# Attention scores from masked fp32 q and k on four row groups instead of split bf16 stacks

**Profile.** How to read it: one execution, slowest core, us unless ns; L and a number is a source line. 1 busy time by engine, 2 the same in 40 slices (tenths; PEclk the granted TensorE clock), 3 DMA queues, 4 the chain that set the end, 5 groups by cost and what they waited for, 6 DMA issues and landing times.

```text
span 4120.6 us, 53725 instructions
## 1 busy us (share of the span) xinstructions
PE 3320.5 (81%) x16472; PEld 1735.2 (42%) x16472; DVE 2531.7 (61%) x5579; ACT 1717.0 (42%) x2723; POOL 685.7 (17%) x767
## 2 busy tenths in 40 slices
PE   7888888888899997788787887886787778678677
PEld 4343343433555555334343343363255236325423
DVE  6646666467222223666646666458947966985795
ACT  3434534455111121453435534435634643663462
POOL 2100111011000001011100111014412421441341
PEclk8898888988899998899899898988997999899899
DMA  2000000000200001000000000110000000000000
GB/s 85 6 1 1 6 1 6 1 1 1 99 0 5 5 8 68 1 6 1 6 1 1 6 1 1 54 42 1 1 12 1 1 1 12 1 1 12 1 1 6
DMA packets 13055, 47.66 MB, mean 12 GB/s; under 512 B 1376, under 2 KB 7776, under 8 KB 11104
## 3 DMA queue, kind: packets, MB, share of 16 engines
q1 hardware_dynamic: 12768, 44.10, 2.9%
HBM read 42.00 MB, written 2.10 MB: 11 GB/s over the span
## 4 chain that ended last, share of the span: by engine, by line
PE 54%; DVE 27%; issue 9%; ACT 5%; POOL 1%; DVEq 1%; DMA 1%; ACTq 0%; SPq 0%; POOLq 0%; another core or an unknown queue 0%
DVE nmax L1193 5%; PE A L950 5%; PE T L915 4%; DVE tmp L1230 4%; DVE tmp L1263 4%; PE T L738 3%; DVE top L1258 3%; PE S L764 3%; PE A L678 3%; PE A L908 3%; ACT stk L501 3%; PE O L774 3%; PE A L901 3%; PE A L774 3%; PE A L738 2%
## 5 line engine op out<-in xcount | busy, mean ns | idle before, releaser
L530 ACT ACTIVATE pT<-S 128x512 f32<-128x512 f32 x1024 | 549.8, 601 | 454.2 <-PE S L764 451.6
L501 ACT ACTIVATE stk<-T 96x1024 bf16<-96x1024 bf16 x288 | 276.1, 1034 | 385.2 <-PE T L696 385.2
L1193 DVE TENSOR_REDUCE nmax<-T 128x1 f32<-128x512 f32 x512 | 351.1, 686 | 135.0 <-PE T L738 125.2
L864 PE MATMUL T<-ident,pn 128*128 128x128 f32 x1344 | 232.9, 300 | 199.1 <-ACT pT L346 179.5
L764 PE MATMUL S<-stk 98*128 98x512 bf16 x1024 | 373.4, 390 | 21.0 <-ACT pT L530 20.9
L448 POOL TENSOR_TENSOR pn<-probs 128x512 f32<-128x512 f32 x256 | 324.6, 1268 | 393.0 <-ACT probs L557 393.0
L1193 DVE TENSOR_REDUCE nmax<-A 128x1 f32<-128x512 f32 x512 | 348.5, 681 | 3.9 <-PE A L738 1.5
L416 POOL TENSOR_SCALAR rstd<-mv 128x4 f32<-128x4 f32 x48 | 11.0, 230 | 1976.6 <-DVE mv L1082 1976.6
L696 PE MATMUL T<-identh,qk_tok 128*96 128x128 bf16 x2304 | 180.3, 233 | 130.7 <-ACT stk L501 85.1
L557 ACT ACTIVATE probs<-tmp,nmax 128x512 f32<-128x512 f32 x256 | 184.7, 722 | 231.5 <-DVE tmp L1230 231.5
L864 PEld LDWEIGHTS T<-ident,pn 128*128 128x128 f32 x1344 | 152.5, 148 | 297.0 <-ACT pT L346 265.3
(11 more groups left out here) (200 smaller groups left out, 6110.9 us busy)
## 6 DMA issues: line engine op xcount, KB each, us to landing
W<-in_w SPq DMA_DIRECT2D x4, 2048.0 KB, 12.9
cx<-in_ctxT SPq DMA_DIRECT2D x12, 512.0 KB, 4.2
W<-in_w SPq DMA_DIRECT2D x1, 4358.0 KB, 14.7
W<-in_w SPq DMA_DIRECT2D x1, 3328.0 KB, 16.6
stk<-in_pw SPq DMA_DIRECT2D x2, 1536.0 KB, 6.4
W<-in_w SPq DMA_DIRECT2D x1, 3072.0 KB, 13.6
stk<-in_pw SPq DMA_DIRECT2D x1, 2304.0 KB, 8.8
x_all<-in_x SPq DMA_DIRECT2D x4, 512.0 KB, 14.4
```

Of the source, the lines that this page charges most:

```text
L501: act.activation(qkst[0:STACK, h:h + 8, t * P:(t + 1) * P], STB[j][0:STACK, :].rearrange("p (h n) -> p h n", h=8), ACT.Copy).then_inc(stac ...
L530: act.activation(hT[:, i % 8, :], S[i % NS][:, :], ACT.Exp).then_inc(exp_ready.handle, 1)
L864: x = pe.transpose(T[j % 2][:, k * P:(k + 1) * P], pn[:, j % 3, k * P:(k + 1) * P], ident[:, :])
L1193: dve.tensor_reduce(nmax[:, m:m + 1], first[i % 2][:, :], AX.X, ALU.max, negate=True).then_inc(max_ready.handle, 1)
```

**Old kernel.**

| what | value |
|---|---|
| median of three runs | 4120.77 us (4119.25 to 4126.28) |
| profiled execution, its own time | 4122.38 us |
| its span in the trace | 4120.6 us |
| TensorE matmul (PE) busy | 3320.5 us, 81% |
| VectorE (DVE) busy | 2531.7 us, 61% |
| ScalarE (ACT) busy | 1717.0 us, 42% |
| GpSimd (POOL) busy | 685.7 us, 17% |
| mean granted TensorE clock | 0.907 |
| chain that ended last, by engine | PE 54%, DVE 27%, issue 9%, ACT 5% |

**Task.**

```python
# layer 0 (rope on q and k), layer 2 (biases on q, k, v, no rope)
scores = jnp.einsum('bqhd,bkhd->bhqk', q, k) * scale     # scale = 16 ** -0.5
w = jax.nn.softmax(scores, axis=-1)
out = jnp.einsum('bhqk,bkhd->bqhd', w, v)
...
# layer 3: windows of 128 tokens after a roll by 64, then top-16 over 512 keys
scores = jnp.einsum('bnqhd,bnkhd->bnhqk', q, k) / jnp.sqrt(jnp.float32(D))
top_s, top_i = jax.lax.top_k(scores, TOPK)
```

**Change tried.** q and k are projected feature-major in fp32 (features on partitions, 512 tokens in the free dimension). A group of 128 features is eight heads, two in each 32 rows. ScalarE writes two copies of each projected group, in each of which a mask by partition keeps one head of the two and sets the other's rows to zero; in k's copy one of those zeroed rows is set to one. The scores are fp32 matmuls over 32 rows, so that the four heads of a step lie on four row groups. The negated maxima are written by VectorE into a column of a 128-wide tile, transposed by TensorE, and added to q in the row that meets k's ones. The transposes, parts and stacks of bf16 are gone; the rope of layer 0 is done with a permutation matmul and a cosine and a sine table of the feature-major form. The first scores use three PSUM banks instead of two, and the products one output bank instead of two. Only the first half of q and k is projected ahead of the first scores; v and the second half are projected between the first five steps of first scores. In layer 3 all of it still comes before the scores.

```diff
@@ -137,13 +133,15 @@
-        stk = sb("stk", [P, 2 * H * N // 2])
-        qkst = stk[:, :].bitcast(BF16).rearrange("p (h n) -> p h n", h=2 * H)
-        qk_tok = sb("qk_tok", [P, 2, 2 * H, STACK], BF16)
+        stk = sb("stk", [P, 6 * KC * N])
+        qT = stk[:, 0:4 * N].rearrange("p (g n) -> p g n", g=4)
+        kT = stk[:, 4 * N:8 * N].rearrange("p (g n) -> p g n", g=4)
...
+        left = tmp[:, :].rearrange("p (i n) -> p i n", i=4)
+        biasM = sb("biasM", [P, 16])
+        masks = sb("masks", [P, 4])
+        eights = sb("eights", [P, 8])
+        swap = sb("swap", [P, P])
...
-        mparts = sb("mparts", [P, H * NT, AUG], BF16)
+        negmax = sb("negmax", [P, 2, NT, P])
...
-        STB = [Th[0], Th[1], Th[0], O[:, :].bitcast(BF16)]
+        F = [A[0], A[1], T[1]]
+        RAW = [S[0], S[1], S[1], S[2]]
+        TURNED = [S[2], T[0], T[0], O]
+        VB = [O, S[0]]
...
@@ -417,22 +434,19 @@
+            def qkv(L, b, n):
+                if L == 0:
+                    for gi in range(4):
+                        i = 4 * n + gi
+                        pool.wait_ge(raw_read.handle, raw_read.at(L, b, i + 1))
+                        pool.tensor_tensor(hT[:, gi, :], left[:, gi, :], ropeT[:, 0, :], ALU.mult).then_inc(cos_ready.handle, 1)
+                    return
+                bo = BCOLS[L]["qkv2" if n else "qkv"] + 2 * C
+                for pair in range(2):
+                    v = vz[:, 2 * pair:2 * pair + 2, :, 0:D]
+                    pool.wait_ge(v_out.handle, v_out.at(L, b, 2 * n + pair + 1))
+                    pool.tensor_tensor(v, v, BB[:, bo:bo + C].rearrange("p (o h d) -> p o h d", o=1, d=D).to_broadcast([P, 2, H, D]),
+                                       ALU.add).then_inc(v_ready.handle, 1)
...
@@ -492,14 +519,41 @@
+            def qkv(L, b, n):
+                if L:
+                    act.wait_ge(biasM_ready.handle, biasM_ready.before(L, 1))
+                def raw(m):
+                    for gi in (2 * m, 2 * m + 1):
+                        act.wait_ge(raw_psum.handle, raw_psum.at(L, b, 4 * n + gi + 1))
+                        act.activation(left[:, gi, :], RAW[gi][:, :], ACT.Copy).then_inc(raw_read.handle, 1)
+                def masked(m, p):
+                    for s, dst, ready in ((0, qT, q_ready), (1, kT, k_ready)):
+                        gi = 2 * m + s
+                        src = RAW[gi][:, :] if L else left[:, gi, :]
+                        if p == 0:
+                            there = raw_psum if L else roped
+                            act.wait_ge(there.handle, there.at(L, b, 4 * n + gi + 1))
+                        act.activation(dst[:, 2 * m + p, :], src, ACT.Identity, bias=biasM[:, bias_at(n, s, m, p)],
+                                       scale=masks[:, p:p + 1]).then_inc(ready.handle, 1)
+                def values(pair):
+                    act.wait_ge(v_psum.handle, v_psum.at(L, b, 2 * n + pair + 1))
+                    act.activation(vz[:, 2 * pair:2 * pair + 2, :, 0:D],
+                                   VB[pair][:, :].rearrange("p (t h d) -> p t h d", t=2, d=D), ACT.Copy).then_inc(v_out.handle, 1)
+                if L == 0:
+                    raw(0)
+                masked(0, 0)
+                masked(0, 1)
+                values(0)
+                values(1)
+                if L == 0:
+                    raw(1)
+                masked(1, 0)
+                masked(1, 1)
...
-                            act.activation(hT[:, i % 8, :], S[i % NS][:, :], ACT.Exp).then_inc(exp_ready.handle, 1)
-                    if s and s % NT == 0:
-                        group_out(L, b, att, s // NT - 1, s)
+                            act.activation(hT[:, i % 8, :], S[i % NS][:, :], ACT.Exp, scale=QSC).then_inc(exp_ready.handle, 1)
+                        if r == 1 and s > NT and s % NT == 1:
...
@@ -666,42 +737,72 @@
+            def project(L, b, n, src_kv, m):
+                for s, (name, src) in enumerate((("q", xnT), ("k", src_kv))):
+                    gi = 2 * m + s
+                    if gi == 2:
+                        read = k_ready if L else raw_read
+                        pe.wait_ge(read.handle, read.at(L, b, 4 * n + 2))
+                    if gi == 3 and L == 0:
+                        pe.wait_ge(turned_read.handle, turned_read.at(L, b, 4 * n + 1))
+                    for k in range(KC):
+                        x = mm(RAW[gi][:, :], w(L, name + ("2" if n else ""), k, m * P, (m + 1) * P), src[:, k, :], start=k == 0, stop=k == KC - 1)
+                    x.then_inc(raw_psum.handle, 1)
+            def turn(L, b, n, m):
+                for gi in (2 * m, 2 * m + 1):
+                    pe.wait_ge(raw_read.handle, raw_read.at(L, b, 4 * n + gi + 1))
+                    if gi == 2:
+                        pe.wait_ge(turned_read.handle, turned_read.at(L, b, 4 * n + 2))
+                    if gi == 3:
+                        pe.wait_ge(v_out.handle, v_out.at(L, b, 2 * n + 1))
+                    mm(TURNED[gi][:, :], swap[:, :], left[:, gi, :], start=True, stop=True).then_inc(turned_psum.handle, 1)
+            def values(L, b, n, src_kv, pair):
+                if pair:
+                    read, count = (q_ready, 2) if L else (raw_read, 1)
+                    pe.wait_ge(read.handle, read.at(L, b, 4 * n + count))
+                for t in (2 * pair, 2 * pair + 1):
+                    o = (t % 2) * C
+                    for k in range(KC):
+                        x = mm(VB[pair][:, o:o + C], src_kv[:, k, t * P:(t + 1) * P], w(L, "v" + ("2" if n else ""), k), start=k == 0, stop=k == KC - 1)
+                x.then_inc(v_psum.handle, 1)
+            def stage_read(L, b, n):
+                pe.wait_ge(q_ready.handle, q_ready.at(L, b, 4 * n + 4))
+                pe.wait_ge(k_ready.handle, k_ready.at(L, b, 4 * n + 4))
+                pe.wait_ge(v_out.handle, v_out.at(L, b, 2 * n + 2))
+            def v_there(L, b, n):
+                v = v_ready if L else v_out
+                pe.wait_ge(v.handle, v.at(L, b, 2 * n + 2))
             def qkv(L, b, n, src_kv):
-                sfx = "2" if n else ""
-                for t in range(NT + TLAG):
-                    if t < NT:
-                        if t >= 2:
-                            pe.wait_ge(qk_read.handle, qk_read.at(L, b, NT * n + t - 1))
-                        tok = slice(t * P, (t + 1) * P)
-                        for name, src, o in (("q", xnT, 0), ("k", src_kv, C)):
-                            for k in range(KC):
-                                x = mm(A[t % 2][:, o:o + C], src[:, k, tok], w(L, name + sfx, k), start=k == 0, stop=k == KC - 1)
-                        x.then_inc(qk_psum.handle, 1)
-                        if t >= 2:
-                            pe.wait_ge(v_ready.handle, v_ready.at(L, b, NT * n + t - 1))
-                        for k in range(KC):
-                            x = mm(S[t % 2][:, 0:C], src_kv[:, k, tok], w(L, "v" + sfx, k), start=k == 0, stop=k == KC - 1)
-                        x.then_inc(v_psum.handle, 1)
-                    u = t - TLAG
-                    if u >= 0:
-                        pe.wait_ge(stack_dve.handle, stack_dve.at(L, b, NT * n + u + 1))
-                        pe.wait_ge(stack_pool.handle, stack_pool.at(L, b, NT * n + u + 1))
-                        for j, bank in enumerate(STB):
-                            i = 4 * u + j - (2 if j % 2 == 0 else 4)
-                            if i >= 0:
-                                pe.wait_ge(stackT_ready.handle, stackT_ready.at(L, b, NT * 4 * n + i + 1))
-                            for h in range(8):
-                                x = pe.transpose(bank[0:STACK, h * P:(h + 1) * P], qk_tok[:, u % 2, 8 * EIGHT[j] + h, :], identh[:, :])
-                            x.then_inc(stackT_psum.handle, 1)
-                pe.wait_ge(stackT_ready.handle, stackT_ready.at(L, b, NT * 4 * (n + 1) - 2))
-                pe.wait_ge(v_ready.handle, v_ready.at(L, b, NT * (n + 1)))
-            def all_stacks(L, b, n):
-                pe.wait_ge(stackT_ready.handle, stackT_ready.at(L, b, NT * 4 * (n + 1)))
+                if n == 0:
+                    pe.wait_ge(ffn_read.handle, ffn_read.at(L, b, 0))
+                project(L, b, n, src_kv, 0)
+                if L == 0:
+                    turn(L, b, n, 0)
+            def qkv_rest(L, b, n, src_kv, c):
+                if c < 2:
+                    values(L, b, n, src_kv, c)
+                elif c == 2:
+                    project(L, b, n, src_kv, 1)
+                elif c == 3:
+                    if L == 0:
+                        turn(L, b, n, 1)
+                elif c == AHEAD - 1:
+                    stage_read(L, b, n)
+                    if n:
+                        pe.nop().then_inc(cx_used.handle, 1)
...
@@ -723,55 +824,55 @@
+            def soft_attention(L, b, att, src_kv):
                 t0, h0, n = att["t0"], att["h0"], att["n"]
-                first = [T[1], A[1]]
```

(148 more changed lines are left out.)

214 lines of the change are left out of this document (86 added, 128 removed).

**Effect.** Run time went up by 2.3%.

| | before | changed |
|---|---|---|
| median | 4123.52 us (4 runs) | 4219.81 us (4 runs, 4205.84 to 4226.17) |
| ratio, 95% interval | | 1.0228 (1.0196 to 1.0259): slower, by about 2% |
| span of the profiled execution | 4120.6 us | 4224.5 us |

Every run of the changed kernel (4205.84 us and more) took longer than every run of the kernel before (4129.7 us and less). Whether the loss is more or less than 2% the interval leaves open.

The account below looks back on a forecast made before the run. Preparation ahead of the scores, where TensorE waits for VectorE, GpSimd and ScalarE, was taken as all on the path. About 240 us from sixteen softmax attentions plus 120 us from layer 3 made 360 us: 3760 us, range 3520 to 3980.

Parts of the forecast that it names:

- a preparation shortened by about 20 us per softmax attention: Ahead of the scores in sixteen softmax attentions: preparation falls from 29.9 us to 6 to 12 us, taking away about 20 us.
- the price of the scores themselves: In steady softmax steps: eight fp32 scores and the products with v need 3.0 us if four row groups overlap; no gain.
- a step with both scores: Steady softmax step running first and second scores: 3.64 us before, kept near 3.6 us by three banks, reads and maxima rows.
- The overlap: Scores on four row groups: assumed to overlap like four fp32 products on column groups, which take 1.00 us together.
- The first five steps: Softmax steps right behind the preparation, 14.2 us before: take in some 8 us of projections, partly at low clock, 6 us back.
- Layer 3 was to gain 120 us: Layer 3's eight attentions: preparation keeps about half its length, 15 us gained in each, 120 us in all.
- The rival that the prediction named: Scores in sixteen attentions: row groups don't overlap, step 8.8 us instead of 3.64, ending near 4660 us; slower overall 0.11.
- an overlap of only two scores: Steady softmax step if only two scores run together: 4.9 us, and still a gain; no separate chance given.

**Why the prediction was wrong.**

The main cause: the change turns every score from a bf16 matmul of about 0.4 us into an fp32 matmul of about 1.1 us, and TensorE's in-order queue has only three PSUM banks for either kind of score. Four heads on four row groups can run in the time of one, but only three find a bank; the fourth waits 0.65 us for a reader and then takes its 1.1 us behind the others. With the masked q and k kept in bf16 and nothing else altered, the kernel took 3799.18 us in one run instead of 4219.81: the fp32 scores cost 421 us, more than the 398 us that the shorter preparations gave (19.5 us in sixteen softmax attentions, 11.0 and 10.3 us in four attentions each of layer 3).

- The forecast was 3760 us, faster, with a preparation shortened by about 20 us per softmax attention. That term was right: 27.7 us became 8.2 us.
- The step that failed is the price of the scores themselves, which the prediction put at nothing. It took a step with both scores to stay near 3.6 us, "no gain", because four fp32 scores on row groups would overlap as four products on column groups do, in 1.0 us. The overlap was right: three scores took 1.13 us and one alone 1.12 us. But it counted two such waves for the eight scores of a step, 3.0 us with the products, and left 0.6 us for all waits; it named the three banks and didn't work out that a step of four scores meets them. The scores took three waves, 3.0 us, and the step 4.0 us (44.3 instead of 38.1 us over eleven).
- The last steps, which hold second scores alone, had no term in the sum. A plain one measured 3.85 us (25.8 instead of 20.0 us over all). With a fourth bank for the second scores, taken from the first scores, these steps fell to 21.8 us, the shortest to 2.28 us, and four scores with nothing in their way ran in 1.15 us. The first scores, left with two banks, became dearer, and the kernel took 4459.12 us; at full clock the steps with both scores took 50.0 instead of 43.0 us.
- The first five steps were to grow by 6 us and grew by 12.0 us. About 7 us of it are the projections that now stand between them (with these moved ahead of the scores the steps took 20.0 us and the kernel 4266.89 us), and 5 us the fp32 first scores. The prediction's 6 us for the projections was near; it had no term for the scores. The split is rough, since the granted clock of these steps was 0.60 before, 0.88 in the changed kernel and 0.52 with the projections ahead. Little of the projections is hidden: while TensorE projects, VectorE has read its three banks and waits, as behind this projection of v (L771) in the changed kernel, where VectorE's next row maximum (L1274) starts after 4.19 us without work:

```profile
168.85 3.78 PE L771 MATMUL O<-W,cx 128*128 128x256 f32 x8
...
173.84 0.69 DVE L1274 TENSOR_REDUCE negmax<-A 128x1 f32<-128x512 f32 x1 [4.19 <-PE A L840]
```

- Layer 3 was to gain 120 us. Its preparations gave 85 us, and the rest of its attentions took 112 us more (16.9 us in each of four window attentions, 11.1 us in each of four top-16 ones), which the sum had at nothing too: VectorE waits longer for each score, and in the windows the four scores of a head lie in one row group and follow one another (1.15 us for the four in fp32, 0.39 us in bf16). The trace of the changed kernel, costliest groups, the top-16's first maxima and the windows' row maxima, each waiting for its scores (last columns: idle before it, and what ended it):

```profile
L1329 DVE MAX8 top<-S 128x8 f32<-128x512 f32 x256 | 177.0, 691 | 101.7 <-PE S L927 100.7 <-issue 1.0
...
L1316 DVE TENSOR_REDUCE nmax<-S 128x4 f32<-128x512 f32 x64 | 44.1, 690 | 112.2 <-PE S L924 112.2
```

The same groups of the kernel before:

```profile
L1258 DVE MAX8 top<-S 128x8 f32<-128x512 f32 x256 | 174.7, 682 | 23.0 <-PE S L824 22.9
...
L1245 DVE TENSOR_REDUCE nmax<-S 128x4 f32<-128x512 f32 x64 | 43.7, 684 | 21.2 <-PE S L821 20.6
```

VectorE's idle time there rose from 44 to 214 us, while the stretches grew by 112 us; with the scores in bf16 what follows the preparation took 41.0 and 186.0 us, against 40.3 and 185.5 us before and 57.2 and 196.7 us with fp32 scores.

- The rival that the prediction named, no overlap at all and 4660 us, didn't happen. It had the direction and the place right (waits in an in-order queue), but priced it as if every score ran alone; in fact one of four does. The prediction also held that an overlap of only two scores, a step of 4.9 us, would still be a gain. The step measured 4.0 us, and the kernel was slower even so, since the step is only part of the loss: of the 464 us between the forecast gain of 360 us and the loss of 104 us between the two traces, about 99 us lie in the steps with both scores, 93 us in the last steps, 97 us in the first five, 112 us in the rest of layer 3's attentions, and 35 us in layer 3's preparation, which shortened by less than forecast; the rest are small terms.

In the Trainium skill, the page "TensorEngine Tiling (Array Packing)", section "Restrictions and Gotchas", says that row tiling raises the pressure on PSUM, since different row tiles write to different banks. The trace agrees: four row groups and three banks left the fourth score waiting 0.65 to 0.67 us.

What stays open: how short a step with both scores would be with four banks for each kind. All eight banks are in use, so no run shows it, and that the third wave of these steps would go with a fourth bank is argued from the last steps, not shown. The price of the single output bank is open too: with the scores in bf16 TensorE stood idle for it 24.0 us in all, 1.5 us per attention, and no run gave it back its second bank.

**What to carry to other kernels.**

When matmuls are packed on row groups, count the banks before the overlap: here the gain of four at a time needed four free banks at the moment of issue, and with three the last one cost its whole length (1.12 us) plus the wait for a reader (0.67 us). Price a longer instruction by the waves that the banks allow, not by its share of a packed rate, and do so in every stretch that holds it: here the last steps and layer 3 lost twice what the steps with both scores did. A preparation that moves between other work isn't hidden unless the buffers let the other engines work on meanwhile. And read the granted clock of a stretch before its time: two experiments here lost time to a lower clock as well as to the edit.

**What the runs showed of the hardware that was not expected.**

One fp32 score of 32 rows by 512 columns took 1.12 us at a granted clock of 1.00, three on three row groups 1.13 us, and four with four banks about 1.15 us. The changes between row-grouped scores and column-grouped products show no idle time of their own in the trace (products at 213.18 us, taking 1.0 us, next scores at 214.18 us).

The granted clock of the same stretch differed from kernel to kernel. In the first five steps its mean was 0.60 in the kernel before (0.50 in the second attention, the lower level of 1.2 GHz) and 0.88 in the changed kernel, with the projections between the scores. With the projections moved ahead it stayed at 0.52, although TensorE was busy for 19.3 of 20.0 us, with scores alone. In the last steps it was 1.00 in the kernel before and in the changed one, 0.83 with the scores in bf16, where TensorE was busy for 17.1 of 22.4 us, and 0.69 with the products between the scores, where it was busy for 29.6 of 35.7 us.
